# A graph-attention and mean-aggregation layer pair: V in two-unit chunks, sums copied instead of zeroed, masks ahead of the next sign tile, s rows by strip, 15 ring slots

## The chip, the cores and the metric

One core of one Trainium2 chip runs the whole program in one launch. The metric is the device time of one execution in microseconds (us); smaller is better. Below, engines are named as in the profile: PE (matrix engine, with PEld its weight loads), DVE (vector), ACT (scalar), POOL (GpSimd), SP (the queue that only issues transfers here).

## What is computed

```python
def _L0(h, adj, W, a):                      # h = relu(layernorm(x)), N = 8192, D = 64
    Wh = h @ W
    e = (Wh @ a1)[:, None] + (Wh @ a2)[None, :]
    e = leaky_relu(e, 0.2)
    attention = softmax(where(adj > 0, e, -9e15), axis=1)
    return elu(attention @ Wh)
def _L1(x, adj, U):                         # x = relu(layernorm(x1))
    return relu((adj.T @ x) @ U.T / adj.sum(axis=0)[:, None])
x1 = x + _L0(...);  out = x1 + _L1(...)
```

With s = Wh·a1 by row and t = Wh·a2 by column, exp(leaky_relu(s+t)) splits into a product of a row factor and a column factor, one pair of factors for s+t above zero and another for below. So attention needs, per row, two masked sums over columns: adj where s+t is above zero times a matrix V1, and adj where it is below times V2, where V1 and V2 hold the column factors times (Wh, 1).

## The kernel before, in words

The 8192 rows are 16 strips of 512 rows; a strip is 16 units of 512 columns, so there are 256 units `u` (`NU`), in order of strips. POOL loads adj, cast from int32 to fp8, in 64 chunks of 512 rows by 2048 columns (four units each) into a ring of 12 slots (`load`, L214), and each chunk stays until the second layer has used it too.

Per unit: PE transposes the unit's adj words into PSUM (`transposes`, 8 matmuls, L846). ACT writes three of four sign tiles (`below`, L713), DVE the fourth (`below`, L529). DVE combines transposed adj and signs into the two masks of the unit (`masks`, L538 and L542, buffers two deep, sign tiles three deep). PE multiplies the masks with V (`attend`, 32 matmuls, L865) into PSUM, which a strip accumulates over its 16 units. When a strip ends, ACT scales its sums (`scaled`, L724), and POOL, DVE and ACT turn them into x1 and the normalized h2 over the next units (`post`). From unit 28 on (`LAG`), PE also does the second layer's product of a unit 28 units earlier (`sums`, 16 matmuls, L887), and DVE adds it to `acc` in SBUF (`add`, L551). The last 48 of these follow after the last attend.

PE's order in a step of the loop is transposes(u+1), attend(u), sums(u-28). DVE's is add(u-29), below(u+2), [V], masks(u+1), post.

V is built in the first strip, while its units run. It is stored as fp16 high and low parts, for eight column tiles (two units) at a time (a chunk of V). For V1: DVE multiplies the factor into Wh (`v_part`, L591, and two small products for the denominators, L589 and L590), ACT writes the high part (`v_high`, L700), DVE the low part (`v_low`, L599). For V2: POOL multiplies (`v_product`, L252), ACT writes the high part (L698), POOL subtracts and scales for the low part (`v_low`, L260 and L263). The eight chunks of V are made one in each of the first eight units. In this time POOL issues loads 4 to 7 in between; then it sets `acc` to zero (a memset, L281), which DVE's first add needs. PE also sums columns of Wh in units 0 to 7 (`column_sum`, 8 products, which show as 16 matmuls, L832). The chunks of adj 4 to 11 lie over data of the prologue (x, its transpose, Wh), so their loads wait for it. All s values stand broadcast in SBUF (`srow`, 128x8192), loaded by SP in three parts (L186).

Each engine runs its own instructions in the order in which the code issues them, and waits on semaphores counted by the others.

Of the kernel before, what the change touches and what calls it, by code (L numbers as in the profile page):

```python
# [18 lines left out]
SLOTS = 12  # L19
LAG = US + 12  # L20
HELD = (NS * NC - SLOTS) * UC
LAST_POST = {7: 2, 13: 5, 16: 6, 18: 7}
S_PARTS = ((512, 2048), (2048, 5120), (5120, 8192))
# [7 lines left out]
NV = NB // UT  # L31
# [23 lines left out]
def build(nc, x, adj, W, a, U, x1_dram, s_dram, out):  # L55
    with ExitStack() as ctx:
# [13 lines left out]
        srow = sb("s_rows", [P, N], F32)  # L70
# [34 lines left out]
        xs = over(4 * N, P, NB, D)  # L105
        hT = over(6 * N, P, NB // 2, P)
        sq = acc[:, :, 0:D]
        Wh = over(8 * N, P, NB, D + 2)
        at = 8 * N + 4 * NB * (D + 2)
# [7 lines left out]
        vt = [over(at + 3472 + 4160 * i, P, 2, UT, DX) for i in range(2)]  # L117
# [36 lines left out]

        def pair(v):

            return psA[:, 2:4] if v >= HELD and v % 2 else psL

# [7 lines left out]
        @block.sync  # L166
        def _(sp):
            xg = x.rearrange("(g s p b) d -> g p s (b d)", p=P, g=4, b=B)

            def quads(tile):  # L170
                return tile.rearrange("p (s b) d -> p s (b d)", b=B)

            sp.dma_start(quads(xs[:, 0:16, :]), xg[0]).then_inc(sem("x_landed0"), 16)
            sp.wait_ge(sem("i_zeros"), 2)
            sp.dma_start(Wx[0:D, 0:D], W).then_inc(sem("w_landed"), 16)
            sp.dma_start(Wx[D:P, D + 2:2 * D + 2], W).then_inc(sem("w_landed"), 16)
            sp.dma_start(quads(xs[:, 32:48, :]), xg[2]).then_inc(sem("x_landed2"), 16)
# [6 lines left out]
            for k, (lo, hi) in enumerate(S_PARTS):  # L184
                row = s_dram.rearrange("b p -> (b p)").unsqueeze(0)[:, lo:hi]
                sp.dma_start(srow[:, lo:hi], row.broadcast_to([P, hi - lo])).then_inc(sem(f"s_landed{k}"), 16)  # L186
# [23 lines left out]
        def _(pool):  # L210
# [37 lines left out]
            def v_product(c):  # L248
                tiles = slice(UT * c, UT * c + UT)
                if c >= 2:  # L250
                    pool.wait_ge(sem("v_lo2"), c - 1)
                pool.tensor_tensor(vt[c % 2][:, 1, :, 0:D], Wh[:, tiles, 0:D],  # L252
                                   columns(ev2, tiles.start, tiles.stop, D), ALU.mult).then_inc(sem("v_t2"), 1)

            def v_low(c):
                tiles = slice(UT * c, UT * c + UT)
                pool.wait_ge(sem("v_t2"), c + 1)
                pool.wait_ge(sem("v_te2"), c + 1)
                pool.wait_ge(sem("v_hi2"), c + 1)
                pool.tensor_tensor(vt[c % 2][:, 1], vt[c % 2][:, 1], V[:, tiles, VP:VP + DX],  # L260
                                   ALU.subtract).then_inc(sem("v_rest2"), 1)
                pool.wait_ge(sem("v_rest2"), c + 1)
                pool.tensor_scalar(V[:, tiles, VP + DX:VP + VW], vt[c % 2][:, 1], LOW, 1.0, ALU.mult,  # L263
# [4 lines left out]
            for c in range(NV):  # L268
# [13 lines left out]
            pool.wait_ge(sem("i_mean_Wh"), 1)  # L282
            pool.wait_ge(sem("v_lo1"), NV)
            pool.wait_ge(sem("v_lo2"), NV)
            pool.wait_ge(sem("s_stored"), 16)
            load(2 * B)
# [88 lines left out]
            for u in range(US, NU + LAG):  # L375
# [3 lines left out]
                if u in (US + 3, US + 5, US + 8):  # L379
                    load(2 * B + 1 + (u - US - 3) // 2)  # L380
# [16 lines left out]
        def _(dve):  # L397
# [120 lines left out]
            def below(u):  # L518

                for k, (lo, hi) in enumerate(S_PARTS):  # L520
                    if u == lo // ROWS * US:
                        need(f"s_landed{k}", 16)
                if u == 0:
# [3 lines left out]
                rows = slice(u // US * ROWS, (u // US + 1) * ROWS)  # L527
                tile = 2 * PAIRS * (u % US) + 2 * PAIRS - 1
                dve.tensor_scalar(G[:, u % GB, PAIRS - 1, :, 1], srow[:, rows], ntcol[:, tile:tile + 1], -1.0,  # L529
                                  ALU.is_lt, ALU.mult).then_inc(g_last, 1)  # L530
# [14 lines left out]
            def add(v):  # L545
# [5 lines left out]
                dve.tensor_tensor(held, held, pair(v)[:, :, 0:GW], ALU.add).then_inc(added, 2)  # L551
# [31 lines left out]
            def v_part(c):  # L583

                tiles, buf = slice(UT * c, UT * c + UT), vt[c % 2]
                if c >= 2:
                    need("v_lo1", c - 1)
                    need("v_lo2", c - 1)
                dve.tensor_scalar(buf[:, 1, :, D], e2[:, tiles], VMAX, None, ALU.mult).then_inc(sem("v_te2"), 1)  # L589
                dve.tensor_scalar(buf[:, 0, :, D], e1[:, tiles], VMAX * LOW, None, ALU.mult).then_inc(sem("v_t1"), 1)  # L590
                dve.tensor_tensor(buf[:, 0, :, 0:D], Wh[:, tiles, 0:D], columns(ev1, tiles.start, tiles.stop, D),  # L591
                                  ALU.mult).then_inc(sem("v_t1"), 1)

            def v_low(c):

                tiles = slice(UT * c, UT * c + UT)
                need("v_hi1", c + 1)
                need("v_t1", 2 * c + 2)
                dve.scalar_tensor_tensor(out=V[:, tiles, DX:VW], in0=V[:, tiles, 0:DX], scalar=-LOW,  # L599
                                         in1=vt[c % 2][:, 0], op0=ALU.mult, op1=ALU.add).then_inc(sem("v_lo1"), 1)  # L600

            v_part(0)
            below(0)
            below(1)
            v_part(1)
            v_low(0)
            masks(0)
            for u in range(NU):
# [16 lines left out]
                if u == 8:  # L625
# [4 lines left out]
                if u == 10:  # L630
# [31 lines left out]
        def _(act):  # L662
# [30 lines left out]
            def v_high(c):  # L693

                tiles, buf = slice(UT * c, UT * c + UT), vt[c % 2]
                need("v_t2", c + 1)
                need("v_te2", c + 1)
                act.activation(V[:, tiles, VP:VP + DX], buf[:, 1], ACT.Copy).then_inc(sem("v_hi2"), 1)  # L698
                need("v_t1", 2 * c + 2)
                act.activation(V[:, tiles, 0:DX], buf[:, 0], ACT.Copy, scale=1 / LOW).then_inc(sem("v_hi1"), 1)  # L700

            need("i_ps_s")
            act.activation(srow[:, 0:ROWS], psA[:, 2, :], ACT.Copy).then_inc(sem("s_first"), 1)
            need("s_first")

            def below(u):

                rows = slice(u // US * ROWS, (u // US + 1) * ROWS)
                after(act, m2_ready, u - GB + 1)
                for q in range(PAIRS):  # L710
                    for l in range(2 - q // (PAIRS - 1)):
                        tile = 2 * PAIRS * (u % US) + 2 * q + l
                        last = act.activation(G[:, u % GB, q, :, l], srow[:, rows], ACT.Sign,  # L713
# [25 lines left out]
            for u in range(NU):  # L739
                for k, (lo, hi) in enumerate(S_PARTS):  # L740
                    if u == lo // ROWS * US:
                        need(f"s_landed{k}", 16)
# [26 lines left out]
        def _(pe):  # L769
# [80 lines left out]
            def attend(u):  # L850

                s, c = divmod(u, US)
                if s == 0:
                    need("v_lo1", 4 * c // UT + 1)
                    need("v_lo2", 4 * c // UT + 1)
# [36 lines left out]
            transposes(0)  # L892
            for u in range(NU):
# [5 lines left out]
                if u < NB // 8:  # L899
                    column_sum(8 * u)  # L900
                if u == 9:
# [48 lines left out]
```

## Time and profile before

| what | us |
|---|---|
| median of three runs | 908.36 |
| lowest and highest run | 906.13, 909.27 |
| the profiled execution, its own time | 909.89 |
| its span, first to last instruction | 907.9 |
| PE busy | 865.9 |
| DVE busy | 723.8 |
| ACT busy | 561.0 |
| POOL busy | 321.3 |

Every row below is of the profiled execution, whose span starts at 0. A busy PE counts matmuls at either of its two clocks, 1.2 and 2.4 GHz; the granted clock is given as a share of 2.4 GHz. Busy time says how much an engine did, not what it waited for; for that, the chain of waits and the rows in order of time are read.

### The profile page before, as it was taken

Reading aid. Unit: us, or ns where it says so; the run is one execution under the profiler, and the core shown is the slowest. Engines: PE = TensorE matmul, PEld = TensorE weight load, DVE = VectorE, ACT = ScalarE, POOL = GpSimd, SP = SyncE. Lnnn points to the kernel's source line nnn. Section 1 sums busy time; section 2 is a strip of 40 time slices with the busy share of each in tenths; the row PEclk is TensorE's granted clock in tenths of the full one; section 3 lists DMA queues with packets and bytes.
Section 4 is the critical chain, followed back from the end, with each engine's and each line's share of the span. In section 5 each row is a group of like instructions: output and inputs, shape, how many; then the busy total and the mean of one; then the engine's idle time right before and its main releaser. Section 6 shows DMA issues by size and latency. Waiting matters only on the chain.

```text
span 907.9 us, 33404 instructions
## 1 busy us (share of the span) xinstructions
PE 865.9 (95%) x14676; PEld 855.1 (94%) x14676; DVE 723.8 (80%) x1258; ACT 561.0 (62%) x994; POOL 321.3 (35%) x593
## 2 busy tenths in 40 slices
PE   5687999999999999999999999999999999999997
PEld 5577999999999999999999999999999999999986
DVE  6897778888787887888787887888787887877676
ACT  4574886657666676657666676657666675777101
POOL 3563334224132424224132424224132434332323
PEclk9688999999999999999999999999999999999999
DMA  7999999796997979796997979796997979770133
GB/s 139 147 200 109 105 109 99 76 105 74 101 100 77 96 78 100 75 105 76 98 102 76 95 78 98 77 106 78 97 102 75 97 77 99 75 82 12 43 71 83
DMA packets 52017, 83.76 MB, mean 92 GB/s; under 512 B 10464, under 2 KB 18720, under 8 KB 51616
## 3 DMA queue, kind: packets, MB, share of 16 engines
q0 software_dynamic: 33792, 67.11, 75.3%
q1 hardware_dynamic: 16880, 13.47, 5.1%
q8 instruction: 115, 1.88, 0.8%
q10 hardware_dynamic: 1200, 1.05, 0.4%
q14 instruction: 30, 0.25, 0.1%
HBM read 278.73 MB, written 4.23 MB: 312 GB/s over the span
## 4 chain that ended last, share of the span: by engine, by line
PE 81%; DVE 9%; issue 3%; ACT 2%; POOL 1%; DVEq 0%; POOLq 0%; ACTq 0%
PE psA L865 45%; PE psL L887 22%; PE psT L846 10%; DVE below L529 3%; PE psA L887 2%; DVE masks L538 2%; DVE masks L542 2%; ACT below L713 2%; DVE V L599 1%; PE psA L926 1%; POOL p L299 0%; DVE sums L551 0%; PE psT L917 0%; DVE adj_ring L589 0%; DVE adj_ring L591 0%
## 5 line engine op out<-in xcount | busy, mean ns | idle before, releaser
L713 ACT ACTIVATE below<-s_rows,t_column 128x512 int8<-128x512 f32 x768 | 484.6, 719 | 81.1 <-DVE masks L538 81.1
L865 PE MATMUL psA<-V,masks 128*128 128x130 f16 x8192 | 512.3, 221 | 20.4 <-DVE masks L542 20.3
L865 PEld LDWEIGHTS psA<-V,masks 128*128 128x128 fp8e4 x8192 | 479.7, 99 | 24.1 <-issue 15.1
L551 DVE TENSOR_TENSOR sums<-sums,psL 128x516 f32<-128x516 f32 x232 | 160.5, 692 | 127.2 <-PE psL L887 117.9
L887 PE MATMUL psL<-h,adj_ring 128*128 128x129 f16 x3712 | 248.4, 220 | 1.2 <-issue 1.0
L887 PEld LDWEIGHTS psL<-h,adj_ring 128*128 128x128 fp8e4 x3712 | 219.6, 98 | 2.2 <-issue 1.6
L538 DVE TENSOR_TENSOR masks<-psT,below 128x1024 uint16<-128x1024 uint16 x256 | 174.9, 683 | 20.7 <-PE psT L846 15.1
L542 DVE TENSOR_TENSOR masks<-psT,masks 128x1024 uint16<-128x1024 uint16 x256 | 177.0, 691 | 8.9
L529 DVE TENSOR_SCALAR below<-s_rows,neg_t_column 128x512 int8<-128x512 f32 x256 | 160.8, 629 | 0.0
L846 PE MATMUL psT<-ident,adj_ring 128*128 128x128 bf16 x2048 | 157.6, 220 | 0.0
L214 POOL DMA_DIRECT2D adj_ring<-adj x64 | 52.0, 813 | 263.9 <-PE psL L887 242.5
L846 PEld LDWEIGHTS psT<-ident,adj_ring 128*128 128x128 bf16 x2048 | 126.4, 99 | 0.3
L299 POOL TENSOR_TENSOR small<-small 128x4 f32<-128x4 f32 x144 | 33.0, 229 | 86.7 <-DVE small L406 76.5
L724 ACT ACTIVATE att<-psA,alpha 128x130 f32<-128x130 f32 x64 | 24.5, 383 | 55.6 <-PE psA L865 55.6
L732 ACT ACTIVATE p<-p 128x256 f32<-128x256 f32 x16 | 6.7, 418 | 72.1 <-POOL p L299 72.1
L737 ACT ACTIVATE p<-p 128x256 f32<-128x256 f32 x16 | 6.7, 418 | 64.0 <-POOL p L299 64.0
L299 POOL TENSOR_TENSOR att<-att 128x520 f32<-128x520 f32 (+1 forms) x32 | 28.3, 884 | 34.1 <-ACT att L724 32.6
L299 POOL TENSOR_TENSOR p<-p,small 128x256 f32<-128x256 f32 x32 | 22.2, 693 | 48.8 <-DVE small L558 48.8
L299 POOL TENSOR_TENSOR p<-xb,small 128x256 f32<-128x256 f32 x16 | 10.0, 627 | 70.4 <-DVE small L563 70.4
L299 POOL TENSOR_TENSOR p<-p 128x256 f32<-128x256 f32 x32 | 24.7, 773 | 10.7 <-ACT p L732 9.5
L765 ACT ACTIVATE adj_ring<-psT 128x512 f32<-128x512 f32 x8 | 4.8, 597 | 38.1 <-PE psT L917 38.1
L887 PE MATMUL psA<-h,adj_ring 128*128 128x129 f16 x384 | 25.8, 220 | 0.1
(131 smaller groups left out, 422.6 us busy)
## 6 DMA issues: line engine op xcount, KB each, us to landing
adj_ring<-adj POOLq DMA_DIRECT2D x64, 1024.0 KB, 14.7
s_rows<-s_dram SPq DMA_DIRECT2D x2, 1536.0 KB, 18.9
xb<-x SPq DMA_DIRECT2D x16, 128.0 KB, 7.5
x_dram<-xb SPq DMA_DIRECT2D x16, 128.0 KB, 2.4
out<-adj_ring SPq DMA_DIRECT2D x8, 256.0 KB, 2.6
adj_ring<-x SPq DMA_DIRECT2D x2, 512.0 KB, 5.9
adj_ring<-x ACTq DMA_DIRECT2D x2, 512.0 KB, 6.4
s_rows<-s_dram SPq DMA_DIRECT2D x1, 768.0 KB, 9.3
```

The lines of the kernel that those rows point to most:

```text
L214: pool.dma_start(ring[:, slot * N:(slot + 1) * N].rearrange("p (b j) -> p b j", b=B), adj.rearrange("(s p b) j -> s p b j", p=P, b=B)[s, : ...
L299: pool.tensor_tensor(out_, in0, in1, op).then_inc(sem(name), 1)
L529: dve.tensor_scalar(G[:, u % GB, PAIRS - 1, :, 1], srow[:, rows], ntcol[:, tile:tile + 1], -1.0, ALU.is_lt, ALU.mult).then_inc(g_last, 1)
L538: dve.tensor_tensor(M[:, u % 2, 1, :], pTw[u % 2], G[:, u % GB].rearrange("p q i l -> p (q i l)").bitcast(U16), ALU.bitwise_and).then_inc( ...
L542: dve.tensor_tensor(M[:, u % 2, 0, :], pTw[u % 2], M[:, u % 2, 1, :], ALU.bitwise_xor).then_inc(m1_ready, 1)
L551: dve.tensor_tensor(held, held, pair(v)[:, :, 0:GW], ALU.add).then_inc(added, 2)
L599: dve.scalar_tensor_tensor(out=V[:, tiles, DX:VW], in0=V[:, tiles, 0:DX], scalar=-LOW, in1=vt[c % 2][:, 0], op0=ALU.mult, op1=ALU.add).the ...
L713: last = act.activation(G[:, u % GB, q, :, l], srow[:, rows], ACT.Sign, bias=tcol[:, tile:tile + 1])
L724: act.activation(att[:, b, k, :], psA[:, b, VW * k:VW * k + VW], ACT.Copy, scale=factor[:, n:n + 1]).then_inc(att_ready, 1)
L846: last = pe.transpose(pT[u % 2][:, q * ROWS + b * P:q * ROWS + b * P + P], words[:, start:start + WORDS - PAIRS + 1:PAIRS], ident[:])
L865: last = pe.matmul(psA[:, b, VW * k:VW * k + VW], mask[:, q, b * P:b * P + P, l], V[:, tile, VP * k:VP * k + VW], start=(c == 0 and q == 0 ...
L887: last = pe.matmul(sum_bank(v, i)[:, HW * t:HW * t + HW], ring[:, start:start + P], h2[:, s % 3, b, 0:HW], start=(t == 0 and b == 0), stop ...
```

## The change

The sums are no longer set to zero: DVE copies the first strip's product into `acc` and adds from the second on. DVE issues masks(u+1) ahead of below(u+2), and V's parts behind both. V is cut into nine chunks: two of one unit, then seven of two units, and one of the latter is made per two units. The denominator columns of V are made once for all chunks. The s rows are loaded per strip, four strips deep, by SP after a strip's x1 is stored. In the first unit ACT writes two sign tiles and DVE two. The ring has 15 slots and seven of them are free from the start, the later loads stand between POOL's `post` steps of strip 0. PE does three column sums ahead of the first attend and the other five in every second unit. `HELD` keeps its value, 208. The diff, cut (in this order: constants, s rows, SP, POOL, DVE's add, DVE's loop, ACT's loop, PE's loop):

```diff
-SLOTS = 12
+SLOTS = 15
-HELD = (NS * NC - SLOTS) * UC
+HELD = NU - 3 * US
+SPARE = 7
+SR = 4
+V_CHUNKS = ((0, 4), (4, 8)) + tuple((8 * i, 8 * i + 8) for i in range(1, 8))
+LATE_LOADS = {US + 1: 9, US + 4: 10, US + 8: 11, US + 12: 12, US + 15: 13, US + 18: 14}
...
-        srow = sb("s_rows", [P, N], F32)
+        srow = sb("s_rows", [P, SR, ROWS], F32)
...
+                if s + SR < NS:
+                    sp.wait_ge(g_ready, US * (s + 1))
+                    sp.wait_ge(g_last, US * (s + 1))
+                    s_row(s + SR)
...
             v_product(0)
             for c in range(NV):
                 if c + 1 < NV:
                     v_product(c + 1)
                 v_low(c)
-                if c == 2:
-                    pool.wait_ge(sem("i_ps_Wh"), 16)
+                if c == 7:
+                    pool.wait_ge(sem("i_ps_hT"), 8)
                     pool.wait_ge(sem("i_sq"), 4)
-                    load(B)
-                if c == 5:
-                    load(B + 1)
-            for n in range(B + 2, 2 * B):
-                load(n)
-            pool.wait_ge(sem("i_sumsq"), 4)
-            pool.memset(acc[:], 0.0).then_inc(sem("i_sums"), 1)
...
+                if c in (2, 3, 5, 7, 8):
+                    load({2: B, 3: B + 1, 5: B + 2, 7: B + 3, 8: B + 4}[c])
+            pool.wait_ge(sem("i_ps_Wh"), 16)
...
-                dve.tensor_tensor(held, held, pair(v)[:, :, 0:GW], ALU.add).then_inc(added, 2)
+                if v < US:
+                    dve.tensor_copy(held, pair(v)[:, :, 0:GW]).then_inc(added, 2)
+                else:
+                    dve.tensor_tensor(held, held, pair(v)[:, :, 0:GW], ALU.add).then_inc(added, 2)
...
             for u in range(NU):
-                if u == LAG + 1:
-                    need("i_sums")
                 if LAG < u <= HELD + LAG:
                     add(u - LAG - 1)
+                if u + 1 < NU:
+                    masks(u + 1)
                 if u + 2 < NU:
                     below(u + 2)
-                if u + 2 < NV:
-                    v_part(u + 2)
-                if u + 1 < NV:
-                    v_low(u + 1)
+                if u == 0:
+                    v_part(2)
+                if u % 2 == 0 and u // 2 + 2 < NV:
+                    v_low(u // 2 + 2)
+                if u % 2 == 1 and u // 2 + 3 < NV:
+                    v_part(u // 2 + 3)
                 if u == 1:
                     row_factors()
-                if u + 1 < NU:
-                    masks(u + 1)
...
+                if u < 2:
+                    v_high(u)
                 below(u)
-                if u < NV:
-                    v_high(u)
+                if u % 2 == 1 and u // 2 + 2 < NV:
+                    v_high(u // 2 + 2)
...
             transposes(0)
+            for i in range(3):
+                column_sum(8 * i)
             for u in range(NU):
...
-                if u < NB // 8:
-                    column_sum(8 * u)
+                if u % 2 and u < 10:
+                    column_sum(8 * (u // 2 + 3))
```

Two places show how the order moves.

DVE in the first strip, before, from masks(1) to masks(2): a sign tile, a whole chunk of V (two small products, the product, the low part), then the two mask steps.

```order
L538 TENSOR_TENSOR masks<-psT,below 128x1024
L542 TENSOR_TENSOR masks<-psT,masks 128x1024
L529 TENSOR_SCALAR below<-s_rows,neg_t_column 128x512
L589 TENSOR_SCALAR adj_ring<-adj_ring 128x8
L590 TENSOR_SCALAR adj_ring<-adj_ring 128x8
L591 TENSOR_TENSOR adj_ring<-adj_ring 128x8x64
L599 SCALAR_TENSOR_TENSOR V<-V,adj_ring 128x8x65
```

DVE in the first strip of the changed kernel, from masks(3) on: masks, sign tile and one half of a chunk's work, then the same again with the other half.

```order
L556 TENSOR_TENSOR masks<-psT,below 128x1024
L560 TENSOR_TENSOR masks<-psT,masks 128x1024
L546 TENSOR_SCALAR below<-s_rows,neg_t_column 128x512
L617 SCALAR_TENSOR_TENSOR V<-V,adj_ring 128x8x64
L556 TENSOR_TENSOR masks<-psT,below 128x1024
L560 TENSOR_TENSOR masks<-psT,masks 128x1024
L546 TENSOR_SCALAR below<-s_rows,neg_t_column 128x512
L609 TENSOR_TENSOR adj_ring<-adj_ring 128x512
```

A unit now has one half of a chunk's DVE work, and the masks stand ahead of it.

DVE in the middle of the program, before (here and below `sums` is `acc`):

```order
L551 TENSOR_TENSOR sums<-sums,psL 128x516
L529 TENSOR_SCALAR below<-s_rows,neg_t_column 128x512
L538 TENSOR_TENSOR masks<-psT,below 128x1024
L542 TENSOR_TENSOR masks<-psT,masks 128x1024
L551 TENSOR_TENSOR sums<-sums,psL 128x516
```

and in the changed kernel, at the same place:

```order
L570 COPY sums<-psL 128x516
L556 TENSOR_TENSOR masks<-psT,below 128x1024
L560 TENSOR_TENSOR masks<-psT,masks 128x1024
L546 TENSOR_SCALAR below<-s_rows,neg_t_column 128x512
L570 COPY sums<-psL 128x516
```

The sign tile has moved from ahead of the masks to behind them, and the first strip's adds have become copies.

## Rows read from the trace of the kernel before

**Rows 1.** The page, busy time of each engine over the span.

```profile
PE 865.9 (95%) x14676; PEld 855.1 (94%) x14676; DVE 723.8 (80%) x1258; ACT 561.0 (62%) x994; POOL 321.3 (35%) x593
```

**Rows 2.** Stretches: busy us, count, granted clock, DMA share, GB/s.

```profile
38.90:102.60 63.70, 54.23 (x770) 52.19 (x771) 54.56 (x79) 39.03 (x70) 31.39 (x26) 0.85 1.05 155
102.60:130.90 28.30, 27.53 (x487) 27.28 (x485) 22.57 (x43) 25.45 (x45) 16.01 (x33) 1.00 0.99 105
```

**Rows 3.** Timeline, PE: start, us, instruction, count, [idle before and releaser].

```profile
38.90 3.62 PE L865 MATMUL psA<-V,masks 128*128 128x130 f16 x32 [4.78 <-DVE masks L542]
...
51.77 1.09 PE L832 MATMUL psL<-adj_ring 128*64 128x1 f32 x16
...
76.64 1.98 PE L865 MATMUL psA<-V,masks 128*128 128x130 f16 x32
84.16 3.62 PE L865 MATMUL psA<-V,masks 128*128 128x130 f16 x32 [5.09 <-DVE masks L542]
89.06 1.98 PE L865 MATMUL psA<-V,masks 128*128 128x130 f16 x32
91.32 1.98 PE L865 MATMUL psA<-V,masks 128*128 128x130 f16 x32
...
102.62 1.98 PE L865 MATMUL psA<-V,masks 128*128 128x130 f16 x32
...
130.77 1.98 PE L865 MATMUL psA<-V,masks 128*128 128x130 f16 x32
```

**Rows 4.** Groups by line and form, 30 to 92 us: busy us, mean ns.

```profile
L713 ACT ACTIVATE below<-s_rows,t_column 128x512 int8<-128x512 f32 x45 | 28.9, 710 | 12.0 <-DVE masks L538 12.0
...
L260 POOL TENSOR_TENSOR adj_ring<-adj_ring,V 128x520 f32<-128x520 f32 x8 | 9.7, 1214 | 8.2 <-ACT V L698 8.2
...
L252 POOL TENSOR_TENSOR adj_ring<-adj_ring 128x512 f32<-128x512 f32 x8 | 9.0, 1127 | 1.8 <-DVE adj_ring L577 1.4
L538 DVE TENSOR_TENSOR masks<-psT,below 128x1024 uint16<-128x1024 uint16 x13 | 8.9, 682 | 5.7 <-PE psT L846 5.7
L542 DVE TENSOR_TENSOR masks<-psT,masks 128x1024 uint16<-128x1024 uint16 x12 | 8.3, 692 | 0.4
L263 POOL TENSOR_SCALAR V<-adj_ring 128x520 f16<-128x520 f32 x8 | 7.0, 878 | 0.7
L281 POOL MEMSET sums<- 128x8256 f32 x1 | 7.0, 6997 | 0.0
```

**Rows 5.** Single lines, 30 to 92 us: ns min/median/max, first and last start.

```profile
L599 DVE SCALAR_TENSOR_TENSOR V<-V,adj_ring x8: 683/1206/3009, 36.1 to 68.4; 128x520 f16<-128x520 f16 x8
...
L589 DVE TENSOR_SCALAR adj_ring<-adj_ring x8: 160/594/1115, 31.8 to 65.1; 128x8 f32<-128x8 f32 x8
...
L591 DVE TENSOR_TENSOR adj_ring<-adj_ring x8: 678/680/1535, 32.7 to 65.2; 128x512 f32<-128x512 f32 x8
...
L529 DVE TENSOR_SCALAR below<-s_rows,neg_t_column x14: 473/482/7909, 34.2 to 90.8; 128x512 int8<-128x512 f32 x14
```

**Rows 6.** The chain of waits, 340 to 400 us: start, us, what.

```profile
342.02 1.81 PE psA L865 x32
...
345.19 1.81 PE psA L865 x32
...
348.61 1.88 DVE below L529
...
351.88 1.99 PE psA L865 x32
...
355.22 1.81 PE psA L865 x32
```

**Rows 7.** Timeline, all engines, 346 to 362 us: POOL at the strip's end.

```profile
348.32 0.74 POOL L214 DMA_DIRECT2D adj_ring<-adj  x1 [11.91 <-PE psL L887]
...
349.08 1.12 POOL L299 TENSOR_TENSOR att<-att 128x520 f32<-128x520 f32 x1
```

**Rows 8.** The chain of waits, whole span: first and thirteenth late attend.

```profile
147.12 1.99 PE psA L865 x32
...
761.39 1.99 PE psA L865 x32
```

**Rows 9.** Load 4's issue and landing.

```profile
L214 POOL DMA_DIRECT2D adj_ring<-adj x1: 813/813/813, 44.9 to 44.9; - x1
...
DMA to landing us min/median/max: 29.5/29.5/29.5
```

More of the change, by code:

```diff
@@ L30 @@
 UT = 8
-NV = NB // UT
+NV = len(V_CHUNKS)
 HW = D + 1 + D
@@ L116, in build @@
         tm, stT = over(at + 3456, P, 1), over(at + 3460, 1, 1)
-        vt = [over(at + 3472 + 4160 * i, P, 2, UT, DX) for i in range(2)]
+        vt = [over(at + 3472 + 4096 * i, P, 2, UT, D) for i in range(2)]
+        te = over(at + 3472 + 8192, P, 2, NB)
+        e12 = over((SPARE + 4) * N + 4 * NB * (D + 2), P, 2, NB)
+        Vk = V[:].rearrange("p n (k w) -> p k n w", k=2)
         diag = M[:].rearrange("p a b n -> p (a b n)").bitcast(F32)[:, 0:ROWS].rearrange("p (b n) -> p b n", b=B)
@@ L153, in h_bank, with chunk_of, s_landed @@
             return psT[:, g % 4] if g % 4 < 2 else psA[:, g % 4]
+        def chunk_of(u):
+            return u if u < 2 else 2 + (u - 2) // 2
+        def s_landed(s):
+            return sem(f"s_landed{s % SR}"), 16 * (s // SR + (1 if s % SR else 0))
         def pair(v):
@@ L183, in _, with s_row @@
             sp.wait_ge(sem("s_stored"), 16)
-            for k, (lo, hi) in enumerate(S_PARTS):
-                row = s_dram.rearrange("b p -> (b p)").unsqueeze(0)[:, lo:hi]
-                sp.dma_start(srow[:, lo:hi], row.broadcast_to([P, hi - lo])).then_inc(sem(f"s_landed{k}"), 16)
+            def s_row(s):
+                row = s_dram.rearrange("b p -> (b p)").unsqueeze(0)[:, ROWS * s:ROWS * s + ROWS]
+                sp.dma_start(srow[:, s % SR, :], row.broadcast_to([P, ROWS])).then_inc(sem(f"s_landed{s % SR}"), 16)
+            for s in range(1, SR):
+                s_row(s)
             xv = x.rearrange("(s p b) d -> s p b d", p=P, b=B)
@@ L378, in _ @@
                     post(s, k)
-                if u in (US + 3, US + 5, US + 8):
-                    load(2 * B + 1 + (u - US - 3) // 2)
+                if u in LATE_LOADS:
+                    if LATE_LOADS[u] == SPARE + 4:
+                        pool.wait_ge(sem("i_mean_Wh"), 1)
+                        pool.wait_ge(sem("v_lo1"), NV)
+                        pool.wait_ge(sem("v_lo2"), NV)
+                        pool.wait_ge(sem("s_stored"), 16)
+                    load(LATE_LOADS[u])
                 v = u - LAG
@@ L518, in below @@
             def below(u):
-                for k, (lo, hi) in enumerate(S_PARTS):
-                    if u == lo // ROWS * US:
-                        need(f"s_landed{k}", 16)
+                if u % US == 0 and u:
+                    dve.wait_ge(*s_landed(u // US))
                 if u == 0:
@@ L526, in below @@
                 after(dve, m2_ready, u - GB + 1)
[L527 to L530, printed above, removed]
+                for l in range(0 if u == 0 else 1, 2):
+                    tile = 2 * PAIRS * (u % US) + 2 * PAIRS - 2 + l
+                    last = dve.tensor_scalar(G[:, u % GB, PAIRS - 1, :, l], srow[:, u // US % SR, :],
+                                             ntcol[:, tile:tile + 1], -1.0, ALU.is_lt, ALU.mult)
+                last.then_inc(g_last, 1)
             def masks(u):
@@ L583, in v_part @@
             def v_part(c):
-                tiles, buf = slice(UT * c, UT * c + UT), vt[c % 2]
+                lo, hi = V_CHUNKS[c]
                 if c >= 2:
                     need("v_lo1", c - 1)
[L588 to L591, printed above, removed]
+                dve.tensor_tensor(vt[c % 2][:, 0, 0:hi - lo, :], Wh[:, lo:hi, 0:D], columns(ev1, lo, hi, D),
@@ L592, in v_part @@
                                   ALU.mult).then_inc(sem("v_t1"), 1)
             def v_low(c):
-                tiles = slice(UT * c, UT * c + UT)
+                lo, hi = V_CHUNKS[c]
                 need("v_hi1", c + 1)
-                need("v_t1", 2 * c + 2)
-                dve.scalar_tensor_tensor(out=V[:, tiles, DX:VW], in0=V[:, tiles, 0:DX], scalar=-LOW,
-                                         in1=vt[c % 2][:, 0], op0=ALU.mult, op1=ALU.add).then_inc(sem("v_lo1"), 1)
+                need("v_t1", c + 1)
@@ L602, in _ @@
+                dve.scalar_tensor_tensor(out=V[:, lo:hi, DX:DX + D], in0=V[:, lo:hi, 0:D], scalar=-LOW,
+                                         in1=vt[c % 2][:, 0, 0:hi - lo, :], op0=ALU.mult,
+                                         op1=ALU.add).then_inc(sem("v_lo1"), 1)
             v_part(0)
+            dve.tensor_scalar(te, e12, VMAX * LOW, None, ALU.mult).then_inc(sem("v_te"), 1)
             below(0)
-            below(1)
             v_part(1)
             v_low(0)
+            need("v_te")
@@ L607, in _ @@
+            need("v_den_hi")
+            dve.scalar_tensor_tensor(out=Vk[:, :, :, DX + D], in0=Vk[:, :, :, D], scalar=-LOW, in1=te, op0=ALU.mult,
+                                     op1=ALU.add).then_inc(sem("v_den_lo"), 1)
             masks(0)
+            below(1)
+            v_low(1)
             for u in range(NU):
-                if u == LAG + 1:
-                    need("i_sums")
                 if LAG < u <= HELD + LAG:
                     add(u - LAG - 1)
+                if u + 1 < NU:
+                    masks(u + 1)
@@ L739, in _ @@
             for u in range(NU):
-                for k, (lo, hi) in enumerate(S_PARTS):
-                    if u == lo // ROWS * US:
-                        need(f"s_landed{k}", 16)
+                if u % US == 0 and u:
+                    act.wait_ge(*s_landed(u // US))
                 if u >= US and u % US == 2:
```

59 lines of the change are left out of this document (27 added, 32 removed).

## The prediction

> **What bounds the kernel now.** First the page: PE is busy for 865.9 us, 95% of the span, and DVE for 80% [rows 1]. An average says little here, so I cut the span into stages and asked of each whether PE was waiting. The reader is to see in [rows 2] that the first strip, from its first attend at 38.90 us to the first attend of strip 1 at 102.62 us, has PE busy for 54.23 of 63.70 us at a mean granted clock of 0.85 of 2.4 GHz, while the next stretch, 102.60 to 130.90, has it busy for 27.53 of 28.30 at full clock.
>
> Then PE in order of time [rows 3]. A unit without second-layer sums takes 91.32 - 89.06 = 2.26 us when nothing holds it; five of them run like that from 91.32 to 102.62. Sixteen such units are 36.2 us, but the first strip took 63.72. So 27.6 us are over, and 8 x 1.09 = 8.7 us of them are column sums (one of 1.09 us at full clock); the other 19 are waits and matmuls at the low clock. The first eight units, which build V, take (76.64 - 38.90) / 8 = 4.72 us each. The two units after them, 76.64 to 91.32 less one normal unit, 7.52 and 4.90 us: the first waits 5.09 us for the masks, the attend that follows runs at 1.2 GHz (3.62 us where 1.98 is the rule).
>
> Last the middle of the program, by the chain of waits [rows 6]. A unit takes 345.19 - 342.02 = 3.17 us, all of it PE. At a strip's end two units take 351.88 - 345.19 = 6.69 in place of 6.34, with a DVE sign tile of 1.88 us in the chain, and the unit after that takes 3.34. That is 0.35 + 0.17 = 0.52 us lost. Thirteen strips begin like this, with late attends from 147.12 to 761.39 us [rows 8]: twelve strip lengths of 51.19 us, where 16 units would be 50.7. So there are two places to gain: the first strip, by up to 27 us, and thirteen strip ends, by 0.52 each.
>
> **First strip.** DVE sets the pace there. A unit of before has DVE do two mask steps (0.68 + 0.69, [rows 4]), a sign tile (0.48), two small products (0.16 each), the V product (0.68) and the low part (0.68; all at their shortest, [rows 5]): 3.53 us. To that comes what these wait. The low part has a median of 1.21 where 0.68 is the shortest, the first small product 0.59 where 0.16 is, the V product hardly waits (median 0.68): 0.52 + 0.43 = 0.95 us a chunk. Sum 4.48, near the 4.72 seen. So the account holds within 0.25 us.
>
> After the change a chunk serves two units, and the small products are gone. Per two units: 2 x (1.37 + 0.48) + 0.68 + 0.68 = 5.06, with start gaps some 5.2. The waits come from POOL, whose three V steps a chunk (1.13 + 1.21 + 0.88 = 3.22 us, [rows 4]) have kept their number and length. I keep 0.95 a chunk, and 0.15 for what the removed products had absorbed: 1.1. So 6.3 us per two units, 3.15 each. ACT needs 3 x 0.62 to 0.71 for signs [rows 4] and half a chunk's two copies, under 2.7 a unit; PE 2.26 and, in the first ten units, half a column sum of 1.09, so 2.8. DVE stays the slowest. Fourteen units at 3.15 are 44.1, the last two at PE's 2.26 are 4.5.
>
> The beginning: PE idled 4.78 us ahead of its first attend [rows 3]; three column sums (3.3 us) now fill that gap, and ACT has one sign tile less in the way. I leave the first attend at 38.9. It ran at the low clock (3.62 us) and I expect so again, and ACT waits once for DVE's row factors behind unit 1, as before: 1 us for both together. So strip 1's first attend comes at 38.9 + 44.1 + 4.5 + 1 = 88.5 in place of 102.6: **14.1 us saved**. The memset, 7.00 us on POOL [rows 4], with a sign tile of 7.91 us beside it [rows 5], lies inside this: the two odd units of 7.52 and 4.90 become ordinary ones.
>
> Bounds: if DVE never waits, PE is next: 10 x 2.26 + 5 x 1.09 + 6 x 2.26 = 41.6, first attend at 80.5, 22.1 saved. If each of DVE's V steps and sign tiles waits for all that POOL does, a chunk adds 3.22 in place of 1.1: 8.4 per two units, 14 x 4.2 + 4.5 = 63.3, nothing saved. The first row that speaks between them is the V product's median of 0.68, its own shortest time: one kind of step in three waits for nothing, so I stay near the middle value.
>
> **Strip ends.** The sign tile at 348.61 lasts 1.88 where 0.48 is usual. In that time POOL issues a load (348.32, 0.74 us) and starts on the strip's result (349.08, 1.12 us) [rows 7]; the tile ends some 0.3 us after POOL's step. The Trainium skill, SBUF — State Buffer, section Who interferes with whom, says that a DVE instruction in a two-port mode and a GpSimd instruction take one pair of ports in turn, each for its whole length, and that tensor_scalar can run in such a mode. By that rule the wait itself stays, and the change gains only if nothing urgent is queued behind it. What was queued behind it were the masks of the next unit, for which PE waited. Now the masks go first; they read one operand from PSUM and show no such waits (means 0.68 and 0.69, [rows 4]). Behind the tile now stands the next add, which has a whole unit's slack: DVE's work in a unit is 0.69 + 1.37 + 0.48 of 3.17 us. So the tile may lose its 1.4 us and still be done a unit ahead of its masks: **13 x 0.52 = 6.8 us saved**; bounds 0 (the wait returns one unit later) and 6.8.
>
> **What costs nothing, and its cover.** A copy in place of an add reads and writes the same; if it were slower, the 0.6 us of slack a unit would cover that. The s rows: by the code's shapes 3 x 128 x 512 words, 0.75 MB, go out ahead of strip 0 where 3.75 MB did; each later row is sent three strips early, behind an x1 store that SP waits for anyway. Loads: chunk 4, issued at 44.9, landed 29.5 us later, at 74.4 [rows 9]; PE now wants it for unit 16, some 86 us, not 100, and there is less s traffic ahead of it. At the 105 GB/s of [rows 2] a chunk of 1.05 MB takes 10.0 us, and four units without sums 9.04, so three chunks eat 3 us of 12. Without that margin each chunk would cost about 1 us. The three more slots let loads run further ahead; PE waited for none. The end of the program is the same work in the same order: 0.
>
> **Sum.** 14.1 + 6.8 = 20.9. Profiled execution: 909.89 - 20.9 = 889.0. The median of three is 908.36, 1.5 us below the profiled one, so I forecast 887.5.
>
> **Rivals.**
> *DVE waits for nothing*: POOL's steps then fall beside the masks, and PE's own work is the limit in the first strip. 22.1 + 6.8: 879.5. For it: the V product's median. Against it: the low part's. 0.15.
> *The strip-end wait only moves*: the late tile delays the next masks. 908.36 - 14.1 = 894.3. Against it: 0.6 us of slack in each unit, and two tiles of lead. 0.14.
> *The port rule bites in full*: with the V steps behind the masks, DVE asks for the ports just when POOL's subtraction begins, and waits for each of its steps. Strip 0 stays where it was; 908.36 - 0.4 - 6.8 = 901. The rows show waits of a third of this. 0.06. The rule of the Trainium skill named above (SBUF — State Buffer, Who interferes with whom), taken for every one of these steps, would give this case.
> *Slower*: the first strip stays at 1.2 GHz. The column sums at the front keep PE occupied with little work, and pauses follow. At that clock an attend is 3.62 us, so transposes 0.9 and a column sum about 1.9 by the same factor; 10 x (4.5 + 0.95) + 6 x 4.5 = 81.5, 17.8 over the 63.7 of now, less 6.8: 919.4. It decides if the low clock holds for more than some 30 us of the strip; before, with longer pauses, the mean over it was 0.85 [rows 2]. 0.03.
> *Nothing comes of it*: chunks come late for a reason not seen, and the wait moves too: 908. 0.03.
> My forecast's own case, 884 to 892: 0.59.
>
> **How the numbers follow.** The range must leave out no more than 2 in 10: it takes in both first rivals and the middle of the wait's bounds, 878 to 897, and leaves out the last three (0.12) and a little of the edges. About 0.3% is what a measurement of this kernel can tell from no change (2.7 us). Faster by more than that: 0.59 + 0.15 + 0.14 + 0.06 = 0.94; the same 0.03; slower 0.03.
>
> **What would show it.** Strip 1's first attend near 88 us, and the first strip's units at 3.1 to 3.2 us; no memset; the DVE sign tile at a strip's end still long, but no longer in the chain of waits, and 50.7 us from strip to strip. I am wrong if the first attend of strip 1 comes after 97 us, if strips still take 51.2, or if PE waits for a load between 80 and 130 us.

## The result, and the profile after

The changed kernel takes 899.22 us (median of five runs, 898.51 to 901.88) beside 908.58 for the kernel before, a ratio of 0.9901 with a 95% interval of 0.9886 to 0.9917. That is 9.4 us less where 20.9 were forecast, and above the range of 878 to 897. The profiled execution took 898.51 us, its span 896.7; the span is 11.2 us shorter than before, and this is the difference that the rows below account for.

The first strip, and the stretch behind it up to unit 28, by stretches (length, then busy us of PE, PEld, DVE, ACT and POOL, granted clock, DMA share, GB/s), beside [rows 2]:

```profile
40.20:90.80 50.60, 45.82 (x725) 44.11 (x723) 45.15 (x68) 38.16 (x67) 23.05 (x24) 0.95 1.06 120
90.80:120.30 29.50, 27.64 (x485) 27.20 (x483) 24.07 (x43) 26.04 (x47) 16.66 (x34) 1.00 1.06 121
```

PE in order of time, beside [rows 3]: attends of units 0, 2, 16, 24 and 28.

```profile
40.24 2.84 PE L893 MATMUL psA<-V,masks 128*128 128x130 f16 x32
...
48.68 3.50 PE L893 MATMUL psA<-V,masks 128*128 128x130 f16 x32 [1.77 <-DVE masks L560]
...
90.83 1.98 PE L893 MATMUL psA<-V,masks 128*128 128x130 f16 x32
...
111.16 1.99 PE L893 MATMUL psA<-V,masks 128*128 128x130 f16 x32 [1.18 <-DVE masks L560]
...
120.26 1.98 PE L893 MATMUL psA<-V,masks 128*128 128x130 f16 x32
```

The first strip is 90.83 - 40.24 = 50.6 us long, 63.7 before. It began 1.3 us later, and units 16 to 28 take 29.4 us where they took 28.2 (130.77 - 102.62 in [rows 3]).

The chain of waits at the strip end that [rows 6] shows:

```profile
342.12 1.81 PE psA L893 x32
...
345.28 1.81 PE psA L893 x32
...
348.45 1.81 PE psA L893 x32
...
351.62 1.81 PE psA L893 x32
```

Every unit takes 3.17 us here, and no DVE step stands in the chain any more.

What was not forecast stands between 150 and 165 us. The timeline of all engines there:

```profile
158.38 0.79 POOL L237 DMA_DIRECT2D adj_ring<-adj  x1 [6.45 <-issue]
159.19 0.63 POOL L312 TENSOR_TENSOR p<-xb,small 128x256 f32<-128x256 f32 x1
159.90 0.61 POOL L312 TENSOR_TENSOR p<-p 128x256 f32<-128x256 f32 x1
...
160.54 0.42 DVE L587 TENSOR_REDUCE small<-p 128x4 f32<-128x256 f32 x1 [5.48 <-POOL p L312]
...
160.88 0.69 DVE L570 COPY sums<-psL 128x516 f32<-128x516 f32 x1
...
161.62 1.91 PE L915 MATMUL psL<-h,adj_ring 128*128 128x129 f16 x16 [4.29 <-DVE sums L570]
```

Read from the bottom: PE waits for DVE's copy of the sums, DVE stands in `post` waiting for POOL's square, and POOL issues its two steps only after a load, ahead of which it sat idle for 6.45 us. The idle time is put down to "issue": no semaphore that the profile shows ended it. The load that had been under way the longest was issued at 128.5 and landed 29.6 us later, at 158.1, 0.3 us before POOL went on:

```profile
L237 POOL DMA_DIRECT2D adj_ring<-adj x1: 742/742/742, 128.5 to 128.5; - x1
...
DMA to landing us min/median/max: 29.6/29.6/29.6
```

POOL's loads in this stretch all look like this:

```profile
118.75 0.74 POOL L237 DMA_DIRECT2D adj_ring<-adj  x1 [0.21 <-issue]
...
128.47 0.74 POOL L237 DMA_DIRECT2D adj_ring<-adj  x1 [8.98 <-issue]
...
138.48 0.74 POOL L237 DMA_DIRECT2D adj_ring<-adj  x1 [9.28 <-issue]
...
148.12 0.84 POOL L237 DMA_DIRECT2D adj_ring<-adj  x1 [3.41 <-issue]
```

Loads go out 10 us apart, each some 0.3 us after the landing of an earlier one. In units 37 to 41 the attends come 6.3 us late by this (attend by attend, against 3.17 us).

### The profile page after: what moved, and what is told of

It is laid out like the page before. It is cut to its first block, busy times and chain, and to the rows that moved or that the text cites. A ratio compares the mean times of both kernels' runs of the same rounds, so it can differ in the third digit from the quotient of the medians.

```text
span 896.7 us, 33437 instructions
## 1 busy us (share of the span) xinstructions
PE 863.2 (96%) x14676; PEld 854.8 (95%) x14676; DVE 700.0 (78%) x1247; ACT 561.4 (63%) x996; POOL 306.9 (34%) x595
## 3 DMA queue, kind: packets, MB, share of 16 engines
q8 instruction: 115, 1.88, 0.8%
q10 hardware_dynamic: 1200, 1.05, 0.4%
## 4 chain that ended last, share of the span: by engine, by line
PE 83%; DVE 5%; ACT 4%; issue 2%; POOL 2%; POOLq 0%; DVEq 0%; ACTq 0%
PE psA L893 45%; PE psL L915 23%; PE psT L872 11%; ACT below L738 3%; PE psA L915 2%; DVE masks L556 1%; DVE masks L560 1%; POOL p L312 1%; DVE below L546 1%; PE psA L956 1%; ACT att L749 0%; POOL att L312 0%; DVE sums L572 0%; PE psT L947 0%; ACT V L724 0%
## 5 line engine op out<-in xcount | busy, mean ns | idle before, releaser
L572 DVE TENSOR_TENSOR sums<-sums,psL 128x516 f32<-128x516 f32 x216 | 149.6, 692 | 125.7 <-issue 113.3
L237 POOL DMA_DIRECT2D adj_ring<-adj x64 | 50.7, 792 | 258.5 <-PE psL L915 223.1
L546 DVE TENSOR_SCALAR below<-s_rows,neg_t_column 128x512 int8<-128x512 f32 x257 | 137.6, 536 | 0.3 <-ACT s_rows L729 0.3
L312 POOL TENSOR_TENSOR p<-p,small 128x256 f32<-128x256 f32 x32 | 19.7, 614 | 40.1 <-DVE small L579 40.0
L312 POOL TENSOR_TENSOR p<-p 128x256 f32<-128x256 f32 x32 | 21.8, 681 | 10.2 <-ACT p L757 8.9
```

The lines of the kernel that those rows point to most:

```text
L237: pool.dma_start(ring[:, slot * N:(slot + 1) * N].rearrange("p (b j) -> p b j", b=B), adj.rearrange("(s p b) j -> s p b j", p=P, b=B)[s, : ...
L312: pool.tensor_tensor(out_, in0, in1, op).then_inc(sem(name), 1)
L546: last = dve.tensor_scalar(G[:, u % GB, PAIRS - 1, :, l], srow[:, u // US % SR, :], ntcol[:, tile:tile + 1], -1.0, ALU.is_lt, ALU.mult)
```

## The experiments

Theory Q: POOL can have three loads under way. A fourth issue blocks POOL until one has landed, and since the change asks for three more chunks while DMA is already busy all the time, POOL blocks ahead of strip 1's `post` steps; DVE and PE queue behind them. Theory R: the new stall comes from another part of the change, the copies into the sums or the s rows on SP's queue.

**Loads round 12 slots**, everything else kept:

```diff
-SLOTS = 15
+SLOTS = 12
+RING = 15
-        ring = sb("adj_ring", [P, SLOTS * N], F8)
+        ring = sb("adj_ring", [P, RING * N], F8)
-LATE_LOADS = {US + 1: 9, US + 4: 10, US + 8: 11, US + 12: 12, US + 15: 13, US + 18: 14}
+LATE_LOADS = {US + 1: 9, US + 4: 10, US + 8: 11}
```

> The changed kernel with loads that go round 12 slots, as before, in the same memory; the three late loads 12, 13 and 14 are gone and the first reload comes at unit 31 as before. Theory Q (POOL can have three loads under way; a fourth blocks it until one lands, and strip 1's post steps, DVE and PE queue behind it): the 5.8 us stall at unit 40 and POOL's idle times of 3 to 9 us ahead of load issues between 118 and 190 us vanish, time 899.2 - 6 = 893. Theory R (the stall comes from the copies into the sums or from the s rows on SP's queue, both kept here): the stall stays, time 899.

Measured: 892.85 us, ratio 0.9828 (0.9799 to 0.9858). No stall is left between units 28 and 236. What POOL waited for from 115 to 200 us, in the changed kernel (us in total, times, longest):

```profile
POOL adj_ring L237 <- issue: 28.3, 5, 9.3
POOL adj_ring L237 <- PE psL L915: 17.7, 2, 9.1
```

and in this one:

```profile
POOL adj_ring L238 <- PE psL L916: 33.2, 3, 14.5
```

The waits of the kind "issue" are gone; the loads wait only for chunks to be used. Units 28 to 236 take 658.7 us, 665.0 in the changed kernel. Theory R falls: this kernel kept both of its causes.

**Twice the descriptor space**, with all 15 slots and the late loads as they were:

```diff
-    nc = bacc.Bacc("TRN2", target_bir_lowering=False, num_devices=1, dynamic_dma_scratch_size=2048)
+    nc = bacc.Bacc("TRN2", target_bir_lowering=False, num_devices=1, dynamic_dma_scratch_size=4096)
-SR = 4
+SR = 3
```

> The changed kernel with twice the space for descriptors of POOL's loads (4096 for 2048 bytes a partition), and s rows three strips deep for four, to make room. Theory Q: the limit of three loads under way doubles, POOL's waits ahead of load issues vanish though DMA is as busy, the stall at unit 40 goes, 893. Theory R, or a limit that is no matter of this space: no effect, 899.

Measured: 891.59 us, ratio 0.9822 (0.9793 to 0.985). Its first loads, in POOL's order of time:

```profile
11.27 0.97 POOL L237 DMA_DIRECT2D adj_ring<-adj  x1
15.89 2.25 POOL L237 DMA_DIRECT2D adj_ring<-adj  x3
```

The fourth load now goes out with the second and third. In the kernel before it stood alone, 0.3 us after the first had landed (issued at 11.30, landed 12.7 us later):

```profile
16.04 1.52 POOL L214 DMA_DIRECT2D adj_ring<-adj  x2
24.32 0.75 POOL L214 DMA_DIRECT2D adj_ring<-adj  x1 [6.76 <-issue]
...
74.67 0.75 POOL L214 DMA_DIRECT2D adj_ring<-adj  x1 [5.59 <-issue]
75.41 7.00 POOL L281 MEMSET sums<- 128x8256 f32 x1
```

The last two rows show the same block once more in the kernel before: load 7 waited 5.59 us, and the memset stood behind it. What an earlier memset would have cost, no run shows.

From 130 to 170 us, the changed kernel and then this one:

```profile
130.00:170.00 40.00, 35.62 (x599) 35.03 (x597) 27.88 (x51) 23.50 (x44) 14.94 (x32) 0.96 1.06 117
130.00:170.00 40.00, 40.00 (x712) 40.00 (x710) 32.24 (x59) 27.43 (x50) 16.17 (x34) 1.00 1.06 117
```

DMA is as busy in both (1.06), but PE is busy for all 40 us here. So a busy DMA is not what cost the time; a POOL that blocks is. By the times of issue and landing up to 210 us, no more than three loads are under way in any of the eleven kernels here with 2048 bytes, and up to four with 4096. Only the space grew here, and the s rows went from four strips deep to three, which the run before this one shows not to be needed: it lost the stall with four. The Trainium skill, DMA: Bandwidth & Descriptors, section SWDGE vs HWDGE vs iDMA, says that descriptors of transfers which GpSimd issues go to rings in a part of SBUF. The edit fits this: 2048 bytes a partition more, for which one strip of s rows (512 values of 4 bytes) made room.

**Late loads spread**: 13 and 14 go out behind strip 1's `post` steps.

```diff
-LATE_LOADS = {US + 1: 9, US + 4: 10, US + 8: 11, US + 12: 12, US + 15: 13, US + 18: 14}
+LATE_LOADS = {US + 1: 9, US + 4: 10, US + 8: 11, US + 12: 12, US + 24: 13, US + 28: 14}
```

> The changed kernel with its 15 slots, loads 13 and 14 issued behind units 40 and 44, after strip 1's post steps, in place of 31 and 34. Theory Q: POOL still blocks now and then, but behind post steps and not ahead of them; the stall at unit 40 shrinks from 5.8 to under 1 us, time 893 to 895. Theory R: no effect, 899.

Measured: 900.48 us, ratio 0.9918 (0.9892 to 0.9945): both expectations missed what happened. The stall at unit 40 is gone, as Q says, but another comes at units 53 to 56. POOL in order of time, the issue of load 14:

```profile
180.04 0.74 POOL L237 DMA_DIRECT2D adj_ring<-adj  x1 [8.28 <-issue]
```

and PE in order of time, the transposes of the unit that needs it:

```profile
210.57 1.03 PE L872 MATMUL psT<-ident,adj_ring 128*128 128x128 bf16 x8 [4.01 <-DMA adj_ring<-adj]
```

Chunk 14 was now asked for at 180, 8.28 us after POOL reached it, landed at 210.5 behind a reload of a later chunk, and PE waited 4.01 us for it. Moving the loads changed who waits. The three extra chunks are not too much for DMA as such: with 4096 bytes they went out between 119 and 144 us, and PE waited for none.

**The sign tile first again**, in the changed kernel:

```diff
-                if u + 1 < NU:
-                    masks(u + 1)
                 if u + 2 < NU:
                     below(u + 2)
+                if u + 1 < NU:
+                    masks(u + 1)
```

> The changed kernel with DVE's sign tile ahead of the masks again, all else kept. If the 0.52 us at each of thirteen strip ends is what the order of these two removed: strips take 51.2 us again in place of 50.7, 899.2 + 6.7 = 906. In the first strip the masks come 0.5 us later a unit, up to 7 us more where DVE sets the pace, but DVE's total is the same, so 0 to 2 more: 906 to 908. Rival: the strip ends owe their gain to the s rows or the deeper ring, 899.

Measured: 905.45 us, ratio 0.9971 (0.9953 to 0.9989). Its chain of waits at the same strip end:

```profile
345.18 1.89 DVE below L546
347.07 0.60 DVE masks L556
...
347.70 0.70 DVE masks L560
...
348.44 1.99 PE psA L893 x32
...
351.79 1.81 PE psA L893 x32
```

The sign tile is back in the chain, and strips take 51.2 us. But strip 1's first attend comes 2.2 us earlier (88.68 for 90.83), and units 16 to 28 take 28.4 us in place of 29.4. So masks first gains 0.52 us at a strip end and loses about 1 us in units 16 to 28. That the total came out as expected is partly luck: the gains at the front were offset by a longer stall behind the late loads (units 28 to 42 lose 10.8 us here, 6.3 in the changed kernel).

**Masks first alone**, in the kernel before, from unit 8 on (the same two blocks exchanged).

> The kernel before with one edit: from unit 8 on DVE issues the masks of the next unit ahead of the sign tile. If the order of these two alone removes the strip-end loss: 13 x 0.52 = 6.7 us at the strip ends, less up to 1 us in units 21 to 24, where the changed kernel with the order undone lost 1.0 us less: 909.1 - 5.7 = 903.4. Rival: it needs the rest of the change (rows by strip, ring): 909.

Measured: 899.11 us, ratio 0.99 (0.9876 to 0.9924), 9.6 less and not 5.7. The strip ends gave their part: units 28 to 236 take 658.7 us, 665.5 in the kernel before. The rest came from the memset, which this kernel still has (timeline):

```profile
76.08 7.00 POOL L281 MEMSET sums<- 128x8256 f32 x1
...
77.53 1.98 PE L867 MATMUL psA<-V,masks 128*128 128x130 f16 x32
77.73 0.69 DVE L538 TENSOR_TENSOR masks<-psT,below 128x1024 uint16<-128x1024 uint16 x1 [1.97 <-PE psT L848]
...
79.06 4.31 DVE L529 TENSOR_SCALAR below<-s_rows,neg_t_column 128x512 int8<-128x512 f32 x1
...
79.78 1.98 PE L867 MATMUL psA<-V,masks 128*128 128x130 f16 x32
```

The sign tile still waits for the memset (4.31 us), but the masks have gone ahead of it, and the attend of unit 9 follows after 2.25 us, where it took 7.52 in [rows 3]. The next one still comes late, after 5.35 us where it was 4.90, so 4.8 us of the stall are gone and not all of it. This one exchange is worth as much as the whole change came to.

**No memset alone**, in the kernel before: the memset and DVE's wait for it go, and `add` copies for `v < US`, as in the change.

> The kernel before with one edit: no memset of the sums, DVE copies in the first strip and adds from the second. The units after V's, 76.64 to 91.32 us, took 7.52 and 4.90 us there and should take 2.3 and 2.8 (a small product stays): 909.1 - 7.3 = 902. The deeper loads 6 and 7 stay where they are. Rival: POOL's waits ahead of loads hold DVE in place of the memset, under 3 us, 907.

Measured: 904.04 us (900.81 to 904.42), ratio 0.9943 (0.992 to 0.9965), 4.7 less and not 7.3. In its profiled execution the two odd units are ordinary (2.3 and 2.7 us), as expected, but units 0 to 7 lie otherwise than before, 1.5 us more in sum; why, and why its runs spread over 3.6 us, was not followed up.

**POOL's subtraction left out** (the product is scaled in its place, so V2's low part isn't formed), on the kernel with loads round 12 slots:

```diff
-                pool.tensor_tensor(rest, rest, V[:, lo:hi, VP:VP + D], ALU.subtract).then_inc(sem("v_rest2"), 1)
-                pool.wait_ge(sem("v_rest2"), c + 1)
-                pool.tensor_scalar(V[:, lo:hi, VP + DX:VP + DX + D], rest, LOW, 1.0, ALU.mult,
+                pool.tensor_scalar(V[:, lo:hi, VP + DX:VP + DX + D], rest, 1 / LOW, 1.0, ALU.mult,
```

> The changed kernel with loads round 12 slots, and without POOL's subtraction for the low part of V2 (nine steps of 1.2 us left out; the low part is then wrong in value). It prices DVE's waits for POOL's V steps in the first strip. If DVE sets the pace there and a third of its 1.1 us of waits a chunk belongs to the subtraction: 7 x 0.37 = 2.6 us less, 890; if half: 889. Rival: PE's own work with the column sums sets the pace, no more than 1 us less, 892 to 893.

Measured: 889.88 us, ratio 0.9784 (0.9752 to 0.9815), 3.0 under the kernel that it edits, though the intervals of the two ratios overlap. The V product there, by groups of line and form:

```profile
L610 DVE TENSOR_TENSOR adj_ring<-adj_ring 128x512 f32<-128x512 f32 x7 | 7.4, 1054 | 0.0
```

and with the subtraction left out:

```profile
L608 DVE TENSOR_TENSOR adj_ring<-adj_ring 128x512 f32<-128x512 f32 x7 | 5.2, 743 | 0.0
```

With the shorter POOL work each of them takes 0.31 us less. The first strip went from 53.6 to 51.1 us but began 1.05 us later, so strip 1's first attend came 1.4 us earlier (90.23 for 91.64). Part of DVE's waits thus belongs to the subtraction. How much of the 3.0 us it is stays open: the two profiled executions differ by 1.7 us (891.36 and 893.05).

**The parts put together**: loads round 12 slots, load 9 ahead of strip 0's `post` steps and load 10 behind unit 21, and the sign tile first below unit 28.

```diff
+            load(9)
-LATE_LOADS = {US + 1: 9, US + 4: 10, US + 8: 11}
+LATE_LOADS = {US + 5: 10, US + 8: 11}
...
-                if u + 1 < NU:
+                if LAG <= u and u + 1 < NU:
                     masks(u + 1)
                 if u + 2 < NU:
                     below(u + 2)
+                if u < LAG:
+                    masks(u + 1)
```

> The changed kernel with loads round 12 slots, load 9 issued ahead of strip 0's post steps and load 10 behind unit 21, and DVE's sign tile ahead of the masks below unit 28 and behind them from there. From the run with loads round 12 slots (892.9): 1.0 us less in units 21 to 24, as where the sign tile stood first, and 0 to 1 for the load issue that stood in the chain there: 891 to 892. Rival: the first strip with the tile first is slower by what DVE loses ahead of the masks, 893 to 895.

Measured: 889.23 us, ratio 0.9786 (0.9766 to 0.9806): 10 us under the changed kernel and 3.6 under the one with loads round 12 slots, more than expected. Units 16 to 28 gave 1.3 us (28.1 for 29.4), as forecast. The larger part, 2.9 us, came in the first strip (strip 1's first attend at 88.79 for 91.64), where the rival had a loss and the expectation nothing.

Two edits of this last kernel changed nothing that can be told apart. The sign tile first from unit 236 on as well:

> The best version so far (loads round 12 slots, load 9 early, sign tile first below unit 28) with the sign tile first again from unit 236 on, where no second-layer sums lie between the attends. There the version before it lost 0.38 + 1.33 us, and the kernels with the tile first 0.21 + 0.93: 0.5 to 0.8 us less, 888.6. Rival: no difference, 889.2.

Measured: 888.88 us, ratio 0.9787 (0.9769 to 0.9805). The trace has the expected gain, 0.5 us less from unit 236 to unit 254; the medians don't resolve it. And the column sums back behind units 0 to 7:

> The same best version with the column sums where they stood before, one behind each of units 0 to 7. If three of them ahead of the first attend fill a gap: PE's work in the first units grows by 3 x 1.1 us, and where PE sets the pace there (the odd units take 2.26 + 1.13 already) the first strip is 2 to 3 us longer, 891 to 892. Rival: they delay the first attend (PE ran them at the low clock in 5.3 us and masks(0) stood ready before) as much as they save, 889.

Measured: 889.2 us (888.75 to 894.99), ratio 0.9805 (0.9781 to 0.983). The three sums did fill a gap, but what they left of it stayed a gap: the first attend came at the same time, here

```profile
38.04 3.63 PE L897 MATMUL psA<-V,masks 128*128 128x130 f16 x32 [4.12 <-DVE masks L562]
```

and in the kernel that was edited

```profile
33.01 3.12 PE L862 MATMUL psL<-adj_ring 128*64 128x1 f32 x48
...
38.07 3.62 PE L897 MATMUL psA<-V,masks 128*128 128x130 f16 x32 [1.39 <-DVE masks L562]
```

and the first strip is as long with either (50.6 and 50.7 us). With the sums behind the units PE works without a pause from its first attend to unit 8, at 3.39 us a unit once the clock is full; with three of them ahead it waits for masks in units 2 and 3 instead. So what PE saved behind the first attend was no gain; that both end alike is not explained further.

## Why the prediction was wrong

**The step that failed** is "The three more slots let loads run further ahead; PE waited for none", under what costs nothing. It asked whether PE would wait for a chunk, found 12 us of margin, and stopped. It did not ask who issues the loads and what stands behind them on that engine. Three more chunks were to be fetched between units 28 and 34, with DMA busy all the time (share 1.06 to 1.07) and three loads already under way; POOL blocked on its issues, strip 1's `post` waited behind them, and units 37 to 41 lost 6.3 us. The runs with 12 slots and with more descriptor space both give it back (892.9 and 891.6). The trace of before had shown the limit: a load that waited 6.76 us for "issue" and went out as the first one landed. It was not counted, as no wait of PE was put down to it.

**First strip, 14.1 us**: it is 13.1 us shorter (50.6 where the sum had 49.6), but the sum came so near because two misses offset each other. Units 0 to 3 took 17.0 us where it had 4 x 3.15 + 1 = 13.6; units 4 to 13 took 29.1 where it had 31.5. At first ACT held up DVE's masks. Its sign tiles stood behind a high part of V that had waited 5.54 us and behind the row factors, which had waited 2.93; each time three tiles followed, and the masks came right after them (timeline; the second wait, 2.27 us, is read so by its times, as the last tile ended at 52.21):

```profile
44.55 0.63 ACT L724 ACTIVATE V<-adj_ring 128x512 f16<-128x512 f32 x1 [5.54 <-DVE adj_ring L609]
...
47.12 0.69 DVE L556 TENSOR_TENSOR masks<-psT,below 128x1024 uint16<-128x1024 uint16 x1 [1.21 <-ACT below L738]
...
49.96 0.26 ACT L778 ACTIVATE alpha<-alpha 128x64 f32<-128x64 f32 x1 [2.93 <-DVE alpha L533]
...
52.30 0.69 DVE L556 TENSOR_TENSOR masks<-psT,below 128x1024 uint16<-128x1024 uint16 x1 [2.27 <-issue]
```

The 1 us put down for this and for the low clock was too little. In units 4 to 13 DVE works nearly without a gap, so there it sets the pace, as forecast. Per chunk it waited 1.04 us over the shortest times: 0.36 in the low part, 0.28 in the product, 0.20 in each of two sign tiles (means of 1.05, 0.96 and 0.68 us); 1.1 had been put down. But two units without such waits take 4.6 us from start to start and not 5.2 (4.94 from the low part at 67.15 to the next at 72.09, with 0.30 of waiting in one sign tile). The bound by PE alone and the widest reading of the port rule were both far off. That rival's 901 is near the measured time by coincidence, as it left the first strip at its old length.

The strip also began 1.3 us later, which the forecast had not allowed for. The masks of unit 0 were done at 39.1, some 0.4 later than before. The rest comes from the column sums at the front: PE ran the three column sums at the low clock (granted 0.50 from 34 to 40 us) in 5.28 us, where 3.3 were put down, and a transposing step behind them, and only then the first attend. In the run with loads round 12 slots, with the same code up to there, they took 3.18 us and the first attend came at 38.07. The changed kernel, then that run:

```profile
34.20 5.28 PE L858 MATMUL psL<-adj_ring 128*64 128x1 f32 x48
```

```profile
33.02 3.18 PE L859 MATMUL psL<-adj_ring 128*64 128x1 f32 x48
```

So strip 1's first attend came at 90.83 where 88.5 was forecast. It came at 88.6 to 88.8 in the four kernels here that have the sign tile first in this strip, and at 90.8 to 92.5 in the changed kernel and the three that keep masks first and differ from it in slots, late loads or descriptor space (one execution each). By these, masks first costs some 2 us or more in the first strip; by what mechanism, and how much of it is the clock, was not followed up.

**Strip ends, 6.8 us**: 6.8 (units 28 to 236 without the stall). That the order of two DVE steps does it alone is shown from both sides. The forecast had the tile's wait stay, hidden behind the masks. It nearly went: from 200 to 760 us no tile of the changed kernel takes over 1.06 us, and the one at the strip end of [rows 6] takes 0.57 where it took 1.88. Measured from POOL's load and first step it starts 1.3 us later than it did, and that step is then nearly over. The rows, POOL and DVE:

```profile
342.85 1.12 POOL L312 TENSOR_TENSOR att<-att 128x520 f32<-128x520 f32 x1
```

```profile
343.70 0.57 DVE L546 TENSOR_SCALAR below<-s_rows,neg_t_column 128x512 int8<-128x512 f32 x1
```

The rule of the Trainium skill (SBUF — State Buffer, Who interferes with whom) has the later of two such instructions wait for the whole of the other. These rows fit it: in both kernels the tile ends 0.3 us after POOL's step (350.49 and 350.20 before, 344.27 and 343.97 here).

**Left out**: 1.3 us in units 16 to 28. There a unit has 2.26 us and not 3.17, and the masks of units 21 and 24 wait for ACT's sign tiles, which stand behind steps of `post`. With the tile first these units took 28.4 us, so the order of the two DVE steps is part of it; the whole was not taken apart. Masks first also loses 0.6 us from unit 236 to unit 254, and the work behind that is 0.8 us shorter; the forecast had the end at 0.

**The sum** of the parts: 13.1 + 6.8 - 6.3 - 1.3 - 1.3 - 0.6 + 0.8 = 11.2, as in the span. In the medians it is 9.4; the profiled execution was the fastest of the changed kernel's five.

That the parts of the change don't add up was not seen either: masks first alone gave 9.6, as it also takes 4.8 us of the memset's stall out of the path, and no memset alone gave 4.7. The change removes part of the same stall twice.

## What to carry to other kernels

A transfer that an engine issues is also an instruction in that engine's order: before more of them are asked for, count how many can be under way, and look at what stands behind the one that will block. Where an engine waits for a resource that another engine holds, put the urgent work ahead of the waiting step: beside the memset the wait stayed (4.31 us) and one unit got through, at the strip ends the wait itself nearly went. But try such an order stage by stage, as it need not be right everywhere: masks first gained 6.8 us between units 28 and 236 and lost some in the first strip, in units 16 to 28 and at the end. And try the small reordering alone first: here it was worth as much as the whole change.

## What the runs showed of the hardware

With 2048 bytes a partition for descriptors, POOL had at most three loads of 1 MB under way and blocked on the fourth, up to 9.3 us, until some 0.3 us after a landing; with 4096 it issued the fourth at once, and no wait for "issue" shows from 115 to 200 us. Four were the most under way there up to 210 us, so where that limit lies is not shown. The block shows in the trace as idle time ended by "issue", with no releaser, so it is easily read as nothing.
